# Graph stage of a two-layer graph network: other order of SyncE's transfers, and the second layer's contexts behind the next body's first product

## The chip, the cores and the metric

The kernel runs on one core of one Trainium2 chip. The metric is the device time of one execution, in microseconds (us). The engines of the core run side by side, each through its own instructions in order, and wait for each other on semaphores: TensorE (PE, matrix products; PEld is its weight load), VectorE (DVE), ScalarE (ACT), GpSimd (POOL) and SyncE (SP, which here only issues DMA transfers; its queue is SPq in the rows).

## The reference

128 graphs of 64 nodes with 384 features pass through an attention block (with a residual and a layer norm) and then through two graph layers, again with a residual and a layer norm. The change lies in the graph stage, which computes, for each of the two layers:

```python
u = jnp.einsum('bid,bjd->bij', h, h) / temper
a = jax.nn.softmax(u, axis=-1)
delta = a * adjacency_matrix
attn = delta / (jnp.sum(delta, axis=-1, keepdims=True) + 1e-10)
hl = h @ wl.T + b_l
hs = h @ ws.T + b_s
hr = h @ wr.T + b_r
diag_a = jnp.diagonal(attn, axis1=1, axis2=2)
ctx = jnp.einsum('bij,bjd->bid', attn * upper, hl) + diag_a[..., None] * hs \
      + jnp.einsum('bij,bjd->bid', attn * lower, hr)
mean = ctx.mean(-1, keepdims=True)
var = ctx.var(-1, keepdims=True)
o = (ctx - mean) / jnp.sqrt(var + LN_EPS) * g + beta
h = jax.nn.relu(o)
```

After both layers the stage adds its input and normalises once more.

## The kernel before

The attention block runs first and writes its result to `mid`; the graph stage (`graph_block`) reads it from there. The rows of the trace put the graph stage from about 1500 us to the end.

The graph stage works in 32 steps of 256 tokens: four graphs, as two pairs `g` and two tiles `t` of 128 rows. Work on one step is spread over three bodies of a software pipeline (`pipeline`, L89): in body i, layer 0 works on step a = i, layer 1 on step f = i - 1, the last norm on step e = i - 2, and the input of step n = i + 1 is fetched. Body 0 and 1 and the last three are written out, bodies 2 to 30 are a loop; the last full body is body 31. Every engine has its own `body`, and the order of the calls in it is the order of the work on that engine. No scheduler stands behind it.

What one step of a layer needs, by the names in the code (l is the layer; tiles have it as a number at the end in the code, which the rows leave out):

- `transpose_input` (PE, L1069) turns the input, `copy_input` (ACT, L1178 and L1182) copies it to `hT` and a rounded `hT_hi`, `left_input` (POOL, L1386) makes the remainder `hT_lo`.
- `scores` (PE, L1084), `peaks` (DVE, L1268 and L1270), `exps` (ACT, L1190), `attention` (DVE, L1276 to L1296) make the attention matrix; `transpose_sides` (PE, L1117) and `copy_sides` (ACT, L1197) turn its two triangles into `sT`; `own` is its diagonal.
- `products` (PE, L1107): six products n = 0 to 5, three for each tile t (later, earlier, itself), each of nine matmuls, in three PSUM banks in turn. They wait for `hT_lo`. `add_biases` (DVE, L1309) empties each bank into `side` or `itself`.
- `contexts` (PE, L1131) multiplies `sT` by `side` and needs the first five biased products and the previous use of its banks read.
- `move_itself` (SP, L1019) copies `itself` into `acc` with other partitions, in two halves g of two DMAs each: half 0 after biased product 2, half 1 after biased product 5.
- `sum_context` (DVE, L1317) computes acc = acc * own + contexts. It waits for the contexts and for all four DMAs of `move_itself`. `context_moments` (DVE, L1324 and L1328), `norm_layer` (POOL, L1394 to L1401) and `norm_context` (ACT, L1207) follow.
- For step e: `affine` (POOL, L1408 and L1411), `last_sum` (DVE, L1334 to L1343), `norm_terms` (POOL), `last_norm` (ACT, L1215) and the store.

In a full body PE runs: scores(0), products(0) 0 and 1, transpose_input(1), products(0) 2 to 5, scores(1), transpose_sides(0), products(1) 0 to 2, contexts(0), transpose_input(0) of the next step, products(1) 3 and 4, transpose_sides(1), product(1) 5, contexts(1).

SP runs one list too. A transfer whose wait isn't met holds up all that stand behind it. `load_near` fetches the adjacency tile of a layer and waits until `attention` has used the one before it (the first operation of `attention`, L1276):

```python
def load_near(l, j):
    sp.wait_ge(u_near[l].sem, u_near[l].upto(j - 1))
    sp.wait_ge(consts, 1)
    sp.dma_start(near[l][:, :, :], adj_steps[j]).then_inc(near_loaded[l].sem, 16)
```

Of the kernel before, what the change touches and what calls it, by code (L numbers as in the profile page):

```python
# [83 lines left out]
def latest(j):  # L84

    return min(j + 1, STEPS - 1) if isinstance(j, int) else j + 1
# [797 lines left out]
def graph_block(nc, mid, adj, cols, rows, ident, masks, out, stage, piece_in):  # L884
# [3 lines left out]
    with ctx:  # L888
# [106 lines left out]
        @block.sync  # L995
        def _(sp):
            for s in (m_loaded, res_loaded, *near_loaded, *i_moved, stored):
                sp.sem_inc(s.sem, s.whole)
            sp.dma_start(col[:, :], cols).then_inc(const_in, 16)
            sp.dma_start(idn[:, :], ident).then_inc(const_in, 16)  # L1000
            in_steps = mid.rearrange("(s t p) d -> s p t d", t=TILES, p=P)
            out_steps = out.rearrange("(s t p) d -> s p t d", t=TILES, p=P)
            adj_steps = adj.rearrange("(s t p) n -> s p t n", t=TILES, p=P)

            def load_m(n):
                sp.wait_ge(hT_ready[0].sem, hT_ready[0].upto(n - 1))
                sp.wait_ge(consts, 1)
                sp.dma_start(m_in[:, :, :], in_steps[n]).then_inc(m_loaded.sem, 16)
# [6 lines that stand above are left out]
            def move_itself(l, j, g):  # L1015
                sp.wait_ge(prod_biased[l].sem, prod_biased[l].upto(j, g * MATS + ITSELF))
                sp.wait_ge(c_normed[l].sem, c_normed[l].upto(j - 1))
                for t in range(TILES):
                    sp.dma_start(acc[l][g * NODES:(g + 1) * NODES, t, :], itself[l][t * NODES:(t + 1) * NODES, g, :])\  # L1019
                        .then_inc(i_moved[l].sem, 16)  # L1020

            load_m(0)
            load_near(0, 0)
            sp.dma_start(mask[:, :, :], masks).then_inc(row_in, 16)
            sp.dma_start(row[:, :, :], rows).then_inc(row_in, 16)

            def body(i, a, f, e, n):
                if n is not None:
                    load_m(n)
                if a is not None:  # L1030
                    load_near(1, a)
                if n is not None:
                    load_near(0, n)
                if e is not None:
                    sp.wait_ge(g_summed.sem, g_summed.upto(e - 1))
                    sp.wait_ge(consts, 1)
                    sp.dma_start(m_res[:, :, :], in_steps[e]).then_inc(res_loaded.sem, 16)  # L1037
                if a is not None:
                    move_itself(0, a, 0)
                    move_itself(0, a, 1)  # L1040
                if f is not None:
                    move_itself(1, f, 0)
                    move_itself(1, f, 1)
                if e is not None:
                    sp.wait_ge(g_normed.sem, g_normed.upto(e))
                    sp.wait_ge(consts, 1)
                    sp.dma_start(out_steps[e], result[:, :, :]).then_inc(stored.sem, 16)

            pipeline(sp, body)
            sp.wait_ge(stored.sem, stored.upto(STEPS - 1))  # L1050

        @block.tensor
        def _(pe):
# [34 lines left out]
            def products(l, j, first, end):  # L1088

                if first == 0:  # L1090

                    pe.wait_ge(w_left, L0_PIECES if l == 0 else G_PIECES)
                pe.wait_ge(hT_left[l].sem, hT_left[l].upto(j))
                for n in range(first, end):
                    t, m = n // MATS, n % MATS
                    if n >= 3:

                        pe.wait_ge(prod_biased[l].sem, prod_biased[l].upto(j, n - 3))
                    elif l == 0:
                        pe.wait_ge(prod_biased[1].sem, prod_biased[1].upto(j - 2, n + 3))  # L1100
                    else:
                        pe.wait_ge(prod_biased[0].sem, prod_biased[0].upto(latest(j), n + 3))
                    r = (l * MATS + m) * KC
                    terms = [(k, x, w) for k in range(KC) for x, w in
                             ((hT_hi[l], w_hi), (hT_hi[l], w_lo), (hT_lo[l], w_hi))]
                    for q, (k, x, w) in enumerate(terms):
                        mm = pe.matmul(banks[:, 3 + n % 3, 0:D], x[:, k, t * P:(t + 1) * P], w[:, r + k, :],  # L1107
                                       start=(q == 0), stop=(q == len(terms) - 1))
                    mm.then_inc(prod_ready[l].sem, 1)
# [11 lines left out]
            def contexts(l, j):  # L1121
                pe.wait_ge(sT_copied[l].sem, sT_copied[l].upto(j))
                pe.wait_ge(prod_biased[l].sem, prod_biased[l].upto(j, MATS + EARLIER))
                pe.wait_ge(c_summed[1 - l].sem, c_summed[1 - l].upto(j - 2 if l == 0 else latest(j)))
                pe.sem_inc(passed_pe, 1)
                for m in range(2):
                    for t in range(TILES):
                        rows_ = slice(t * NODES, (t + 1) * NODES)
                        for g in range(2):
                            lanes = slice(g * NODES, (g + 1) * NODES)  # L1130
                            mm = pe.matmul(banks[lanes, 6 + t, 0:D], sT[l][rows_, m, lanes], side[l][rows_, g, m, :],  # L1131
                                           start=(m == 0), stop=(m == 1))
                mm.then_inc(c_ready[l].sem, 1)
# [3 lines left out]
            def body(i, a, f, e, n):  # L1137
                if a is not None:
                    scores(0, a)
                    products(0, a, 0, 2)  # L1140
                if f is not None:
                    transpose_input(1, f)
                if a is not None:
                    products(0, a, 2, 6)
                if f is not None:
                    scores(1, f)
                if a is not None:
                    transpose_sides(0, a)
                if f is not None:
                    products(1, f, 0, 3)  # L1150
                if a is not None:
                    contexts(0, a)
                if n is not None:
                    transpose_input(0, n)
                if f is not None:
                    products(1, f, 3, 5)
                    transpose_sides(1, f)
                    products(1, f, 5, 6)
                    contexts(1, f)

            pipeline(pe, body)

        @block.scalar
# [87 lines left out]
        def _(dve):  # L1251
# [60 lines left out]
            def sum_context(l, j):  # L1312
                dve.wait_ge(c_ready[l].sem, c_ready[l].upto(j))
                dve.wait_ge(i_moved[l].sem, i_moved[l].upto(j))
                dve.wait_ge(u_own[l].sem, u_own[l].upto(j))
                for t in range(TILES):
                    dve.scalar_tensor_tensor(out=acc[l][:, t, :], in0=acc[l][:, t, :], scalar=own[l][:, t:t + 1],  # L1317
                                             in1=banks[:, 6 + t, 0:D], op0=ALU.mult, op1=ALU.add)\
                        .then_inc(c_summed[l].sem, 1)
# [24 lines left out]
                ins.then_inc(g_moments.sem, 1)  # L1344

            def body(i, a, f, e, n):
                if e is not None:
                    sum_context(1, e)
                if a is not None:
                    peaks(0, a)  # L1350
                    add_biases(0, a, 0, 1)
                if e is not None:
                    context_moments(1, e)
                if a is not None:
                    add_biases(0, a, 1, 2)
                    attention(0, a)
                    add_biases(0, a, 2, 6)
                if f is not None:
                    peaks(1, f)
                    add_biases(1, f, 0, 2)  # L1360
                    attention(1, f)
                    add_biases(1, f, 2, 3)
                if a is not None:
                    sum_context(0, a)
                    context_moments(0, a)
                if f is not None:
                    add_biases(1, f, 3, 6)
                if e is not None:
                    last_sum(e)
# [125 lines left out]
```

## Time and profile before

| | |
|---|---|
| median of 3 runs | 2496.45 us (2492.58 to 2497.95) |
| the profiled execution | 2494.02 us |
| its span in the trace | 2492.0 us |
| PE busy over the span | 2315.0 us (93%) |
| DVE busy | 1544.6 us (62%) |
| ACT busy | 1167.8 us (47%) |
| POOL busy | 653.7 us (26%) |

The profile gives busy times of each engine; the sum over the span hides that the two stages differ, so the graph stage is read by itself, in windows and as a timeline of one body. A row of the timeline is one instruction or some merged ones, with start and length, and in brackets the idle time of the engine before it and what ended it. The span of one execution is 2.0 us below its time.

### The profile page before, as it was taken

How to read it: one execution, taken by the hardware profiler on the slowest of the kernel's cores; microseconds unless marked ns; L12 is line 12 of the kernel's file. 1: busy time of each engine (PE TensorE's matmuls, PEld its weight loads, DVE VectorE, ACT ScalarE, POOL GpSimd, SP SyncE). 2: the span in 40 equal slices, each digit the busy share in tenths (PEclk: the TensorE clock that was granted, in tenths of full speed). 3: DMA queues.
4: the chain of work that ended last, by engine and by line, in shares of the span. 5: the costliest groups of instructions: out<-in, count | busy, mean ns of one | idle time of the engine just before them, and what ended most of it. 6: DMA issues, size and time to landing. Idle time of an engine off the chain costs nothing. (4 is left out here: it accounts for less than half of the span.)

```text
span 2492.0 us, 59668 instructions
## 1 busy us (share of the span) xinstructions
PE 2315.0 (93%) x20416; PEld 2164.9 (87%) x20416; DVE 1544.6 (62%) x3521; ACT 1167.8 (47%) x2812; POOL 653.7 (26%) x868
## 2 busy tenths in 40 slices
PE   5999999999999999999999957999999999899995
PEld 5999999999999999999999957787887787777784
DVE  5666566675665656656566544666666666666664
ACT  5555555556555565555555532333333333333332
POOL 1112121121121211212112111344443333443343
PEclk8999999999999999999999978999999999999997
DMA  5011110111111111111011022222222222222222
GB/s 177 20 37 33 31 36 27 37 33 31 31 31 37 33 31 30 33 37 33 24 37 33 24 79 69 59 77 68 67 67 68 72 78 69 67 70 67 70 71 59
DMA packets 118084, 127.83 MB, mean 51 GB/s; under 512 B 36128, under 2 KB 114336, under 8 KB 117792
## 3 DMA queue, kind: packets, MB, share of 16 engines
q1 hardware_dynamic: 118048, 127.37, 17.6%
q8 instruction: 20, 0.33, 0.1%
q14 instruction: 16, 0.13, 0.0%
HBM read 70.44 MB, written 25.17 MB: 38 GB/s over the span
## 5 line engine op out<-in xcount | busy, mean ns | idle before, releaser
L1107 PE MATMUL g_banks<-g_w_hi,g_hT_hi 128*128 128x384 f32 x1152 | 407.9, 354 | 18.2 <-issue 12.3
L730 DVE SCALAR_TENSOR_TENSOR gate<-tanh,half 128x256 f32<-128x256 f32 x384 | 163.5, 426 | 380.8 <-ACT tanh L566 376.8
L1107 PE MATMUL g_banks<-g_w_lo,g_hT_hi 128*128 128x384 f32 x1152 | 392.0, 340 | 0.0
L1107 PE MATMUL g_banks<-g_w_hi,g_hT_lo 128*128 128x384 f32 x1152 | 391.7, 340 | 0.0
L330 PE MATMUL hidden<-x1T_hi,w_hi 128*128 128x256 f32 x1152 | 348.6, 303 | 2.1 <-DVE x1T_lo L722 2.1
L564 ACT ACTIVATE half<-hidden,col 128x256 f32<-128x256 f32 x384 | 182.5, 475 | 343.5 <-PE hidden L330 343.5
L330 PE MATMUL hidden<-x1T_lo,w_hi 128*128 128x256 f32 x1152 | 324.8, 282 | 0.0
L330 PE MATMUL hidden<-x1T_hi,w_lo 128*128 128x256 f32 x1152 | 323.8, 281 | 0.0
L828 POOL TENSOR_SCALAR power<-power 128x2 f32<-128x2 f32 x64 | 14.2, 221 | 1083.9 <-ACT squares L552 1083.9
L456 PE MATMUL y<-w_hi,h_hi 128*128 128x384 f32 x768 | 262.4, 342 | 0.0
L456 PE MATMUL y<-w_hi,h_lo 128*128 128x384 f32 x768 | 259.5, 338 | 0.0
L456 PE MATMUL y<-w_lo,h_hi 128*128 128x384 f32 x768 | 259.2, 338 | 0.0
L1107 PEld LDWEIGHTS g_banks<-g_w_hi,g_hT_hi 128*128 128x128 f32 x1152 | 219.8, 191 | 22.6 <-issue 21.0
L330 PEld LDWEIGHTS hidden<-x1T_hi,w_hi 128*128 128x128 f32 x1152 | 217.0, 188 | 13.5 <-issue 2.5
L1309 DVE TENSOR_TENSOR g_side<-g_banks,g_row 128x384 f32<-128x384 f32 x256 | 139.8, 556 | 136.9 <-PE g_banks L1107 136.8
L1107 PEld LDWEIGHTS g_banks<-g_w_lo,g_hT_hi 128*128 128x128 f32 x1152 | 220.3, 191 | 0.0
L1107 PEld LDWEIGHTS g_banks<-g_w_hi,g_hT_lo 128*128 128x128 f32 x1152 | 218.7, 190 | 0.0
L330 PEld LDWEIGHTS hidden<-x1T_lo,w_hi 128*128 128x128 f32 x1152 | 218.6, 190 | 0.0
L330 PEld LDWEIGHTS hidden<-x1T_hi,w_lo 128*128 128x128 f32 x1152 | 217.3, 189 | 0.0
L1131 PE MATMUL g_banks<-g_side,g_sT 64*64 64x384 f32 x1024 | 117.0, 577 | 79.7 <-DVE g_side L1309 78.6
L566 ACT ACTIVATE tanh<-hidden,col 128x256 f32<-128x256 f32 x384 | 180.5, 470 | 0.0
L330 PE MATMUL work<-xT_hi,w_hi 128*128 128x256 f32 x576 | 160.6, 279 | 14.2 <-DVE xT_lo L656 14.2
(137 smaller groups left out, 5389.4 us busy)
## 6 DMA issues: line engine op xcount, KB each, us to landing
g_acc<-g_itself SPq DMA_DIRECT2D x256, 96.0 KB, 2.7
xT_in<-in_xT SPq DMA_DIRECT2D x32, 384.0 KB, 3.2
x_in<-in_x SPq DMA_DIRECT2D x32, 384.0 KB, 3.1
mid<-normed SPq DMA_DIRECT2D x32, 384.0 KB, 2.5
g_m_in<-mid SPq DMA_DIRECT2D x32, 384.0 KB, 3.3
g_m_res<-mid SPq DMA_DIRECT2D x32, 384.0 KB, 4.0
out<-g_result SPq DMA_DIRECT2D x32, 384.0 KB, 2.5
scratch<-scratch SPq DMA_DIRECT2D x128, 50.0 KB, 1.9
```

The source lines that it names most:

```text
L330: mm = pe.matmul(out, left[u](k), right[w](k), start=(n == 0), stop=(n == len(terms) - 1))
L456: mm = pe.matmul(y[:, t, 0:D], hh[:, c % DEPTH, t * P:(t + 1) * P], ww[:, W2 + c, :], start=(c == 0 and n == 0), stop=(c == FC - 1 and n = ...
L564: act.activation(half[:, c % 2, :], hidden[:, c % 2, 0:STEP], ACT.Identity, bias=col[:, C_B1 + c:C_B1 + c + 1], scale=0.5)
L566: act.activation(tanh[:, c % 2, :], hidden[:, c % 2, 0:STEP], ACT.Tanh, bias=col[:, C_B1 + c:C_B1 + c + 1], scale=0.5).then_inc(h_tanh.sem, 1)
L730: dve.scalar_tensor_tensor(out=gate[:, c % 2, :], in0=tanh[:, c % 2, :], scalar=1.0, in1=half[:, c % 2, :], op0=ALU.add, op1=ALU.mult).the ...
L828: pool.tensor_scalar(power[:, :], power[:, :], 1.0 / D, RMS_EPS, ALU.mult, ALU.add).then_inc(ready.sem, 1)
L1107: mm = pe.matmul(banks[:, 3 + n % 3, 0:D], x[:, k, t * P:(t + 1) * P], w[:, r + k, :], start=(q == 0), stop=(q == len(terms) - 1))
L1131: mm = pe.matmul(banks[lanes, 6 + t, 0:D], sT[l][rows_, m, lanes], side[l][rows_, g, m, :], start=(m == 0), stop=(m == 1))
L1309: dve.tensor_tensor(dst, banks[:, 3 + n % 3, 0:D], row[:, R_BIAS + l * MATS + m, :], ALU.add)\
```

## The change

SP's list in a body was load_m(n), load_near(1, a), load_near(0, n), m_res(e), move_itself(0, a, 0), move_itself(0, a, 1), and then layer 1's moves and the store. It is now load_m(n), m_res(e), move_itself(0, a, 0), load_near(0, n), move_itself(0, a, 1), load_near(1, a), and then the same as before.

On PE, contexts(1) of a step no longer ends its body; it stands in the next body, behind that body's product 0 of layer 0. On DVE, sum_context(1) moves with it, from the start of the body to behind the first biased product. All instructions, shapes and transfers stay as they are in kind and number.

```diff
             def body(i, a, f, e, n):
                 if n is not None:
                     load_m(n)
-                if a is not None:
-                    load_near(1, a)
-                if n is not None:
-                    load_near(0, n)
                 if e is not None:
                     sp.wait_ge(g_summed.sem, g_summed.upto(e - 1))
                     sp.wait_ge(consts, 1)
                     sp.dma_start(m_res[:, :, :], in_steps[e]).then_inc(res_loaded.sem, 16)
                 if a is not None:
                     move_itself(0, a, 0)
+                if n is not None:
+                    load_near(0, n)
+                if a is not None:
                     move_itself(0, a, 1)
+                    load_near(1, a)
                 if f is not None:
                     move_itself(1, f, 0)
                     move_itself(1, f, 1)
...
             def body(i, a, f, e, n):
                 if a is not None:
                     scores(0, a)
-                    products(0, a, 0, 2)
+                    products(0, a, 0, 1)
+                if e is not None:
+                    contexts(1, e)
+                if a is not None:
+                    products(0, a, 1, 2)
                 if f is not None:
                     transpose_input(1, f)
...
                     products(1, f, 5, 6)
-                    contexts(1, f)
...
             def body(i, a, f, e, n):
-                if e is not None:
-                    sum_context(1, e)
                 if a is not None:
                     peaks(0, a)
                     add_biases(0, a, 0, 1)
                 if e is not None:
+                    sum_context(1, e)
                     context_moments(1, e)
```

SP's list in the loop body, before:

```order
L1008 DMA g_m_in<-mid 128x2x384
L1013 ISA
L1013 DMA g_near<-in_adj 128x2x64
L1013 ISA
L1013 DMA g_near<-in_adj 128x2x64
L1035 REGISTER_ALU
L1037 ISA
L1037 DMA g_m_res<-mid 128x2x384
L1016 ISA
L1019 DMA g_acc<-g_itself 64x384 x2
L1016 REGISTER_ALU
L1019 DMA g_acc<-g_itself 64x384 x2
```

and in the changed kernel (ISA and REGISTER_ALU rows are waits and their counters):

```order
L1008 DMA g_m_in<-mid 128x2x384
L1031 REGISTER_ALU
L1033 ISA
L1033 DMA g_m_res<-mid 128x2x384
L1016 ISA
L1019 DMA g_acc<-g_itself 64x384 x2
L1013 ISA
L1013 DMA g_near<-in_adj 128x2x64
L1016 REGISTER_ALU
L1019 DMA g_acc<-g_itself 64x384 x2
L1013 ISA
L1013 DMA g_near<-in_adj 128x2x64
```

The first adjacency load of the list, layer 1's, stood ahead of layer 0's four moves into `g_acc`; it now stands behind them.

PE at the start of the loop body, the difference with numbered buffers (`g_side1` is layer 1's):

```order
 L1107 MATMUL g_banks<-g_w_lo,g_hT_hi0 128x384
 L1107 MATMUL g_banks<-g_w_hi,g_hT_lo0 128x384
-L1100 REGISTER_ALU
+L1123 REGISTER_ALU
+L1124 ISA
+L1131 MATMUL g_banks<-g_side1,g_sT1 64x384 x8
 L1107 MATMUL g_banks<-g_w_hi,g_hT_hi0 128x384
 L1107 MATMUL g_banks<-g_w_lo,g_hT_hi0 128x384
```

Layer 1's contexts now stand between layer 0's product 0 and product 1, and no longer at the end of the body before.

## Rows read from the trace of the kernel before

**Rows 1.** Windows: us, busy (instructions) of PE, PEld, DVE, ACT, POOL, granted clock, DMA

```profile
1600.00:2400.00 800.00, 723.86 (x5445) 632.62 (x5444) 509.32 (x1316) 272.85 (x640) 313.70 (x429) 0.96 0.26 71
2030.50:2059.70 29.20, 26.09 (x208) 23.23 (x210) 19.09 (x50) 10.22 (x24) 11.88 (x17) 1.00 0.25 72
900.00:1200.00 300.00, 300.00 (x2952) 291.39 (x2950) 192.00 (x405) 172.56 (x426) 60.33 (x77) 1.00 0.11 31
```

**Rows 2.** Timeline of DVE, last_sum of the first and of the thirtieth step

```profile
1581.91 0.95 DVE L1334 SCALAR_TENSOR_TENSOR g_last<-g_normed,g_m_res 128x768 f32<-128x768 f32 x1
...
2448.73 0.96 DVE L1334 SCALAR_TENSOR_TENSOR g_last<-g_normed,g_m_res 128x768 f32<-128x768 f32 x1
```

**Rows 3.** Waits of PE, 1530 to 2485 us: in total, times, longest

```profile
PE g_banks L1131 <- DVE g_side L1309: 78.6, 30, 3.0
PE g_banks L1107 <- POOL g_hT_lo L1386: 5.8, 8, 0.9
```

**Rows 4.** Timeline of PE (start, length), end of a body and start of the next

```profile
2020.92 1.52 PE L1131 MATMUL g_banks<-g_side,g_sT 64*64 64x384 f32 x16
...
2030.53 1.52 PE L1131 MATMUL g_banks<-g_side,g_sT 64*64 64x384 f32 x16 [2.31 <-DVE g_side L1309]
2031.98 0.92 PE L1084 MATMUL g_banks<-g_hT 128*64 128x64 f32 x24
2033.79 0.44 PE L1107 MATMUL g_banks<-g_w_hi,g_hT_hi 128*128 128x384 f32 x1 [0.88 <-POOL g_hT_lo L1386]
```

**Rows 5.** Timeline of DVE over the same place

```profile
2019.92 0.28 DVE L1276 TENSOR_TENSOR g_att<-g_att,g_near 128x128 f32<-128x128 f32 x1
...
2022.14 0.55 DVE L1309 TENSOR_TENSOR g_itself<-g_banks,g_row 128x384 f32<-128x384 f32 x1
2026.86 1.14 DVE L1317 SCALAR_TENSOR_TENSOR g_acc<-g_acc,g_own,g_banks 128x384 f32<-128x384 f32 x2 [4.17 <-DMA g_acc<-g_itself]
2027.92 1.01 DVE L1324 BATCH_NORM_STATS2 g_stats<-g_acc 128x6 f32<-128x384 f32 x2
...
2030.21 0.55 DVE L1309 TENSOR_TENSOR g_itself<-g_banks,g_row 128x384 f32<-128x384 f32 x1
2030.67 0.95 DVE L1334 SCALAR_TENSOR_TENSOR g_last<-g_normed,g_m_res 128x768 f32<-128x768 f32 x1
...
2033.52 1.14 DVE L1317 SCALAR_TENSOR_TENSOR g_acc<-g_acc,g_own,g_banks 128x384 f32<-128x384 f32 x2 [0.45 <-DMA g_acc<-g_itself]
```

**Rows 6.** Waits of SP's queue, 1530 to 2485 us

```profile
SPq L1013 <- DVE g_att L1276: 377.9, 31, 23.5
```

**Rows 7.** Timeline of SP's queue in that body

```profile
2020.36 0.98 SPq L1013 DMA_DIRECT2D g_near<-in_adj  x2
2021.67 0.37 SPq L1037 DMA_DIRECT2D g_m_res<-mid  x1
2022.23 9.65 SPq L1019 DMA_DIRECT2D g_acc<-g_itself  x8
```

**Rows 8.** Timeline of DVE, biased products 2 and 5 of layer 0 in that body

```profile
2011.09 0.56 DVE L1309 TENSOR_TENSOR g_itself<-g_banks,g_row 128x384 f32<-128x384 f32 x1
...
2015.04 0.56 DVE L1309 TENSOR_TENSOR g_itself<-g_banks,g_row 128x384 f32<-128x384 f32 x1 [1.03 <-PE g_banks L1107]
```

**Rows 9.** The chain that ended last, two products of layer 1 (18 matmuls)

```profile
2045.44 3.20 PE g_banks L1107 x18
```

**Rows 10.** Timeline of POOL: norm terms of layer 0, left_input, last norm's terms

```profile
2029.49 0.19 POOL L1394 TENSOR_SCALAR g_rstd<-g_moments 128x2 f32<-128x2 f32 x1 [12.14 <-DVE g_moments L1328]
...
2030.94 0.76 POOL L1401 TENSOR_SCALAR g_offset<-g_offset 128x2 f32<-128x2 f32 x1 [0.20 <-POOL g_offset L1398]
2031.67 1.82 POOL L1386 TENSOR_TENSOR g_hT_lo<-g_hT,g_hT_hi 128x768 fp32r<-128x768 f32 x1
...
2035.03 0.22 POOL L1401 TENSOR_SCALAR g_f_offset<-g_f_offset 128x2 f32<-128x2 f32 x1 [0.20 <-POOL g_f_offset L1398]
```

**Rows 11.** Timeline of ACT: the end of exps in the next body

```profile
2037.07 0.19 ACT L1190 ACTIVATION_READ_ACCUMULATOR g_att<-g_banks,g_shift 128x1 f32 x1
```

## The prediction

> **What bounds the kernel now.** I read the windows first, to see how far TensorE is from its own work. In the attention stage PE is busy all the time and has its full clock [rows 1]. In the graph stage it is busy 723.86 of 800 us at a granted clock of 0.96, so the graph stage is where time can be had. A body there lasts 29.89 us: the last_sum of step 0 starts at 1581.91 and that of step 29 at 2448.73, 29 bodies later, 866.82 us [rows 2]. The body from 2030.5 to 2059.7 ran at clock 1.00 throughout and took 29.2 us, of which PE worked 26.09 and stood 3.1 [rows 1]. So a mean body loses 3.1 us standing and 29.89 - 29.2 = 0.7 to 0.8 us to stretches at half clock (1.2 instead of 2.4 GHz).
>
> The waits of PE say where it stands: 78.6 us in 30 waits, 2.6 each, before contexts (L1131) until VectorE has biased a product; and up to 0.9 in some bodies before the first product, until POOL has made hT_lo [rows 3]. The timeline shows that wait ending at 2030.53 after 2.31 us, so PE was through with product 5 of layer 1 at 2028.22 [rows 4]. VectorE was late because it had itself stood for 4.17 us, from 2022.69 to 2026.86, in sum_context(0), for the DMAs into g_acc [rows 5]. Contexts(0) had ended at 2020.92 + 1.52 = 2022.44 [rows 4]: the sums lacked nothing but those DMAs. And the DMAs were late because SP issued none before 2022.23, though layer 0's biased products 2 and 5 were there at 2011.65 and 2015.60 [rows 7, 8]. SP stood at load_near(1), whose wait is the first operation of attention(1), at 2019.92 [rows 5]; its queue waits there 377.9 us in 31 bodies [rows 6]. The chain is: attention(1), SP's list, the DMA, sum_context(0), the biases of layer 1, contexts(1). It also delays the norm of layer 0 and with it POOL's hT_lo for the next step.
>
> **Part 1, SP's order.** Layer 0's moves now stand ahead of load_near(1). Half 0 goes when bias 2 is done. Half 1 waits for bias 5, in the row at 2015.60. Two issues take 0.5 us each (eight came within 9.65 us, waits included), and from a biased product 5 to the sums that its DMA releases the trace shows 2033.52 - 2030.76 = 2.8 us [rows 5, 7]. The moves are then down by 2018.4, and sum_context(0) is free at 2022.69, when VectorE arrives: 4.2 us earlier, with 4.3 us of cover. What is late next is VectorE's own arrival; contexts(0) end 0.25 before it. The adjacency load and m_res are moved past each other and past the moves: each is wanted a body or half a body later (attention(1) of the next body, last_sum at its end), and the store and layer 1's moves stay behind attention(1) as they were. I cost these at nothing; their cover is over 10 us.
>
> Take the end of product 5 of layer 1 as zero (2028.22). The sums start at -5.5 instead of -1.4. With the moments they hold VectorE for some 2.4 us, so to -3.1, and the last two biases are then bound by PE: bias 4 is done before product 5 ends, bias 5 at +0.5. The wait of 2.6 us before contexts has no cause left, wherever contexts stand.
>
> **Part 2, the contexts and sums of layer 1 in the next body.** After zero PE now has scores(0), 0.92 us [rows 4], and reaches product 0 of the next step at +0.95. That product needs hT_lo. The chain from the start of sum_context(0) to that product took 2033.79 - 2026.86 = 6.93 us [rows 4, 5], which from -5.5 gives +1.4. Before, contexts(1) (1.45 us) stood ahead of scores and would have covered this; now they stand behind product 0, so up to 0.5 us of waiting is left. But the chain held one row that it need not hold: POOL's last small operation took 0.76 at 2030.94 where the same operation took 0.22 at 2035.03 [rows 10]. It ended (2031.70) when VectorE's L1334 (to 2031.62) did [rows 5]. In the new order last_sum starts at +0.5 and that operation is through at about -1.2, so it should cost 0.22. The wait is then 0.5 - 0.54, nothing. I take nothing and keep 0.5 for the range.
>
> The Trainium skill (GPSIMD Engine Reference, section 1, Specifications) says that GpSimd's memory interface is shared with VectorE and contended by vector instructions with two SBUF inputs. L1334 is one, so the row agrees. By that rule the 0.54 goes; without it a body keeps the 0.5.
>
> One more change of pattern on PE (scores to products and contexts to products, where contexts to scores was one) I set at 0.1 us: the first matmul after such a change lasts 0.44 [rows 4] where 18 in a row take 3.20, or 0.18 each [rows 9], some of it overlapped. Bounds: 0 and 0.25.
>
> The new waits. (a) sum_context(1) stands behind bias 0 and wants the contexts at about 0.95 + 1.6 + 1.5 = +4.1 and its DMAs at 0.5 + 2.8 = +3.3. Behind it on VectorE are the moments, bias 1 (product 4 of layer 0 wants its bank) and attention(0). (b) exps(0) on ACT stands behind last_norm: before, it ended (2037.26) 6.6 us after last_sum started [rows 5, 11], so now at +7.1. VectorE gets to attention(0) at 4.1 + 2.4 + 0.5 = +7.0, and bias 2 follows 2.7 later (2019.92 to 2022.69 [rows 5]), +9.8. Product 5 of layer 0 wants that bank at 4.1 + 1.6 + 0.6 + 3 x 1.6 = +11.1: cover 1.3 us. (c) POOL does the norm of layer 1 before left_input(1). It now gets its input at 4.1 + 2.6 = +6.7 and is through 2.2 later, at +8.9. Product 0 of layer 1 comes at 11.1 + 1.6 + 0.9 + 0.3 = +13.9, and left_input takes 1.82 and 0.3 to release PE, so it may start at +11.8: cover 2.9 us. (d) VectorE has 19.09 us of work in a body [rows 1], so it doesn't become the bound at 26.
>
> **The clock.** With 3 us of standing in a body the granted clock is 0.96 over the stage; where PE never stands it is 1.00 for 300 us on end [rows 1]. With the stand gone I take the clock as held, and the 0.75 us with it.
>
> **The sum.** A body becomes 26.09 + 0.1 = 26.2 us, against 29.89: 3.7 less. Bodies 1 to 30 have this, 30 x 3.7 = 111. In body 31 what follows hangs on sum_context(0) itself, 4.2. Body 0, the fill and the drain stay. 2494.0 - 115 = 2379. The median of the runs is 2.4 above the profiled execution; with it I say 2381.
>
> **Rivals.** First, the clock isn't held: a body keeps the half-clock stretches it has now, 0.75 us x 31 = 23 us, and perhaps the 0.5 as well, 15 us. 2404, at worst 2419. For it: graph bodies have many short changes of pattern that the attention stage lacks. Against it: the body from 2030.5 still had a stand of 0.88 and one of 2.3 and ran at 1.00 [rows 1, 4]. The Trainium skill (TensorE: Matmul & The Clock Gate, section on PSUM-queue depth-cycling) describes a kernel whose clock swings because PE idles briefly between groups; no run here shows that yet.
>
> Second, one of the covers (b) or (c) isn't there, because a chain of four engines is later than single rows say: 1 to 2 us in each body, 31 to 62 us. 2412 to 2443. The cover of (b) is only 1.3 us.
>
> Third, slower than before: layer 1's norm blocks POOL. Its place is sum_context(1), whose DMAs (half 1 of move_itself(1)) are issued last in SP's list, just behind product 5. It decides when they land so late that left_input(1) starts after +11.8, and it beats the whole gain 3.7 us later: the landing would have to slip from +3.3 to 4.1 + 2.9 + 3.7 = +10.7. Each us beyond costs 31 us, so a landing at +11.7 gives 2527. Against it: only one slow transfer in each body would do this, and both rows of that wait (0.45 us) show it landing in time.
>
> Fourth, SP's new order doesn't release the moves, since something else in the list holds them (m_res or the wait on the previous norm). PE's wait stays: within 5 us of 2496. Against it: m_res was issued at once, 0.3 us behind the adjacency loads [rows 7].
>
> **The numbers.** Forecast 0.72 (2381, its own range 2366 to 2396); clock not held 0.12; a cover missing 0.10; no effect 0.02; slower 0.04. The low end is a body at 26.0 with shorter chains on POOL, 31 x 3.9 = 121, and 7 us for what runs differ by. The high end takes in the clock rival and the near end of the second. Range 2366 to 2414. A measurement here can tell 0.2%, 5 us, from no change. Faster 0.94, same 0.02, slower 0.04.
>
> **What would show it.** Right: PE's waits on g_side before L1131 gone; SP's wait on g_att still long but with the g_acc moves in two pairs ahead of it; DVE's wait for the DMA before layer 0's sums gone; bodies of 26.2 us; clock 1.00 over the graph stage. Wrong: a wait of PE for hT_lo before products of layer 1 (c) or for g_itself before product 5 (b); half-clock stretches in full bodies; a DMA wait before layer 1's sums that has grown.

## The result, and the profile after

| | median | range | runs |
|---|---|---|---|
| before, same comparison | 2497.2 us | 2492.58 to 2498.34 | 4 |
| changed | 2383.9 us | 2383.62 to 2384.34 | 4 |

The ratio is 0.955, with a 95% interval of 0.9533 to 0.9566: 113 us less. The forecast was 2381, in a range of 2366 to 2414.

The profiled execution has a span of 2382.1 us, against 2492.0. The windows of the changed kernel answer to [rows 1] (us, busy time of PE, PEld, DVE, ACT and POOL with counts, granted clock, DMA share, GB/s):

```profile
1600.00:2300.00 700.00, 699.75 (x5461) 614.88 (x5455) 514.63 (x1315) 272.13 (x643) 303.59 (x431) 1.00 0.29 81
```

In this window PE stands for 0.25 of 700 us, and the clock is 1.00 where it was 0.96. The last_sum rows, in place of [rows 2] (timeline of DVE):

```profile
1581.46 0.95 DVE L1337 SCALAR_TENSOR_TENSOR g_last<-g_normed,g_m_res 128x768 f32<-128x768 f32 x1
...
2313.63 0.95 DVE L1337 SCALAR_TENSOR_TENSOR g_last<-g_normed,g_m_res 128x768 f32<-128x768 f32 x1
```

They are 28 bodies apart: 732.17 / 28 = 26.15 us a body, against 29.89. PE's waits between 1530 and 2370 us answer to [rows 3]; all that is left lies in the fill and the drain:

```profile
PE g_banks L1107 <- issue: 6.4, 2, 4.6
PE g_banks L1084 <- ACT g_hT L1185: 5.3, 1, 5.3
```

The waits of SP's queue over the same stretch, in place of [rows 6]:

```profile
SPq L1019 <- DVE g_itself L1312: 270.1, 96, 8.9
SPq L1047 <- ACT g_result L1218: 136.2, 31, 4.4
SPq L1013 <- DVE g_att L1279: 105.7, 31, 3.4
```

SP still stands at load_near(1) in each body, since it waits there for attention(1) as before, but it comes there later and stands for 3.4 us (105.7 / 31), where it was 377.9 / 31 = 12.2 on average and 23.5 at most. Its queue in one body shows the moves in front (L1019 twice, L1013 is load_near; timeline of SP, [rows 7]):

```profile
2009.51 1.11 SPq L1019 DMA_DIRECT2D g_acc<-g_itself  x2
2010.85 0.40 SPq L1013 DMA_DIRECT2D g_near<-in_adj  x1
2012.93 1.10 SPq L1019 DMA_DIRECT2D g_acc<-g_itself  x2
2017.68 0.38 SPq L1013 DMA_DIRECT2D g_near<-in_adj  x1
```

and VectorE goes from bias 2 of layer 1 into the sums of layer 0 with no idle time, where [rows 5] had 4.17 us:

```profile
2019.44 0.55 DVE L1312 TENSOR_TENSOR g_itself<-g_banks,g_row 128x384 f32<-128x384 f32 x1
2020.02 1.14 DVE L1320 SCALAR_TENSOR_TENSOR g_acc<-g_acc,g_own,g_banks 128x384 f32<-128x384 f32 x2
```

POOL's chain to hT_lo, in place of [rows 10], and PE behind it:

```profile
2024.10 0.23 POOL L1403 TENSOR_SCALAR g_offset<-g_offset 128x2 f32<-128x2 f32 x1 [0.20 <-POOL g_offset L1400]
2024.29 1.84 POOL L1388 TENSOR_TENSOR g_hT_lo<-g_hT,g_hT_hi 128x768 fp32r<-128x768 f32 x1
```

```profile
2025.45 0.92 PE L1084 MATMUL g_banks<-g_hT 128*64 128x64 f32 x24
2026.38 0.44 PE L1107 MATMUL g_banks<-g_w_hi,g_hT_hi 128*128 128x384 f32 x1
```

The small operation takes 0.23 again, not 0.76, and hT_lo ends at 2026.13, 0.25 before product 0 starts. The profile shows no wait there; the next section finds a small one.

### The profile page after: what moved, and what is told of

It reads as the page before. It is cut to its first block and busy times, and to the rows that moved or that the text cites. A ratio compares the mean times of both kernels' runs of the same rounds, so it can differ in the third digit from the quotient of the medians.

```text
span 2382.1 us, 59642 instructions
## 1 busy us (share of the span) xinstructions
PE 2288.9 (96%) x20416; PEld 2145.6 (90%) x20416; DVE 1550.7 (65%) x3521; ACT 1168.0 (49%) x2812; POOL 638.4 (27%) x868
## 5 line engine op out<-in xcount | busy, mean ns | idle before, releaser
L736 DVE TENSOR_TENSOR h_lo<-gate,h_hi 128x256 fp32r<-128x256 f32 x384 | 161.3, 420 | 4.8 <-ACT h_hi L572 0.9
```

The lines of the kernel that those rows point to most:

```text
L736: dve.tensor_tensor(h_lo[:, c % DEPTH, :], gate[:, c % 2, :], h_hi[:, c % DEPTH, :].bitcast(F32), ALU.subtract)\
```

## The experiments

Each is told against the kernel named with it. "Body" is the distance of two last_sum rows in its trace.

**SyncE's order alone, and contexts alone.** The first has only the changed SP list; PE and VectorE stay as before:

```diff
                 if n is not None:
                     load_m(n)
-                if a is not None:
-                    load_near(1, a)
-                if n is not None:
-                    load_near(0, n)
...
                     move_itself(0, a, 0)
+                if n is not None:
+                    load_near(0, n)
+                if a is not None:
                     move_itself(0, a, 1)
+                    load_near(1, a)
```

> SyncE's new order alone; PE and VectorE keep the order of before (contexts(1) end their body, sum_context(1) opens VectorE's). Theory (the whole gain is the order of the transfers): the wait before contexts goes, contexts(1) stand ahead of scores and cover POOL's chain, one change of pattern less in the body. Bodies of 26.0 to 26.15 us, clock 1.00, 2380 to 2385 us. Rival (both parts are needed, the contexts hide the wait for VectorE's biases): the wait before L1131 stays at 1 us or more a body, 2415 us or more.

Measured: 2373.55 us (ratio 0.9508, 0.9495 to 0.9521), bodies of 25.83 us, clock 1.00. The wait before contexts is gone without moving them. I had expected the changed kernel's time or a little less; it is 9 us faster.

The second is the changed kernel with the SP list of before:

```diff
                 if n is not None:
                     load_m(n)
+                if a is not None:
+                    load_near(1, a)
+                if n is not None:
+                    load_near(0, n)
...
                     move_itself(0, a, 0)
-                if n is not None:
-                    load_near(0, n)
-                if a is not None:
                     move_itself(0, a, 1)
-                    load_near(1, a)
```

> Contexts and sums of layer 1 moved as in the changed kernel, SyncE's order as before. Theory: the wait for the DMAs into g_acc before layer 0's sums stays, hT_lo still comes 5.6 us after the last product, and only scores (0.9 us) stand ahead of it, so PE waits 4.6 us there instead of 2.3 + 0.9, with 1.5 us of contexts no longer used as cover. Bodies of 30.6 us at full clock, with half-clock stretches some 31.4: 2520 to 2550 us, slower than before. Rival (moving the contexts takes the wait away by itself): 78 us less than before, about 2420 us.

Measured: 2600.32 us (1.0407, 1.0387 to 1.0427), 104 us slower than before. PE's waits from 1495 us on, and its windows:

```profile
PE g_banks L1107 <- POOL g_hT_lo L1388: 148.8, 30, 5.6
```

```profile
1600.00:2300.00 700.00, 593.69 (x4261) 509.15 (x4260) 395.68 (x1017) 211.56 (x498) 247.00 (x332) 0.91 0.23 63
```

The place is the expected one, 5.0 us a body before product 0 where 4.6 was worked out. The time is 50 us above the expectation, and the clock, which fell to 0.91, accounts for most of it: bodies last 33.5 us, of which 26.15 + 5.0 leave 2.4, where the expectation had 0.8 for half-clock stretches. So the second part of the change brings nothing by itself: the contexts were cover for POOL's chain, and it gives the cover up.

**Which transfer.** Only load_near(1) moves; load_near(0) and m_res stay ahead of the moves:

```diff
                 if n is not None:
                     load_m(n)
-                if a is not None:
-                    load_near(1, a)
                 if n is not None:
                     load_near(0, n)
...
                     move_itself(0, a, 0)
                     move_itself(0, a, 1)
+                    load_near(1, a)
```

> As before, but SyncE's load_near(1) put behind both halves of move_itself(0); load_near(0) and m_res stay ahead of them. Theory (the one transfer that waits for attention(1) is the culprit): load_near(0) waits for an operation that is over before biased product 2, so this is as good as the whole new order without the contexts' move, within 2 us of 2373.5. Rival (the finer interleaving in the list matters): slower than that by 10 us or more.

Measured: 2372.86 us (0.951, 0.9495 to 0.9526), bodies of 25.83 us. One line moved is the whole gain.

**Where the changed kernel loses 9 us to SyncE's order alone.** It was run again beside these:

> The changed kernel itself, on the same chip as the others of this call, so that differences of a few us can be read. Every theory: 2384 us, as measured.

Measured: 2382.37 us, bodies of 26.15. A version with contexts(1) between scores and product 0:

```diff
                     scores(0, a)
-                    products(0, a, 0, 1)
                 if e is not None:
                     contexts(1, e)
                 if a is not None:
-                    products(0, a, 1, 2)
+                    products(0, a, 0, 2)
...
                     peaks(0, a)
-                    add_biases(0, a, 0, 1)
                 if e is not None:
                     sum_context(1, e)
+                if a is not None:
+                    add_biases(0, a, 0, 1)
+                if e is not None:
                     context_moments(1, e)
```

> As the changed kernel, but contexts(1) stand between scores(0) and product 0 of the next body (VectorE: peaks, sum_context(1), bias 0, moments, bias 1). Theory: contexts and scores lie side by side, so a body has one change of pattern less than the changed kernel (product 0 takes 1.82 us there, product 1 1.76, where 1.59 is usual), and POOL's chain is covered by 1.45 us more. 0.1 to 0.2 us a body, 3 to 5 us less than the changed kernel: 2379 to 2381. Rival (PE's sum doesn't depend on the order): the same as the changed kernel, within 1 us.

Measured: 2374.33 us (0.9513, 0.95 to 0.9526), bodies of 25.83. The direction was right and the size twice what I had said. The chain that ended last shows the pieces of a body (start, us, engine and line, matmuls). Of the changed kernel, run again:

```profile
2025.58 1.83 PE g_banks L1107 x9
2027.41 1.45 PE g_banks L1131 x16
2028.86 1.77 PE g_banks L1107 x9
...
2031.29 6.36 PE g_banks L1107 x36
```

and of SyncE's order alone, with the start of its product 0 from PE's timeline:

```profile
2023.23 3.37 PE g_banks L1107 x18
...
2027.26 6.28 PE g_banks L1107 x36
```

```profile
2022.32 0.92 PE L1084 MATMUL g_banks<-g_hT 128*64 128x64 f32 x24
2023.16 0.44 PE L1107 MATMUL g_banks<-g_w_hi,g_hT_hi 128*128 128x384 f32 x1
```

Two products with contexts between them take 1.83 + 1.77 = 3.60, side by side 3.37: 0.23 more. But each piece is counted from the end of the one before, so the 0.23 holds a later start of product 0 as well: from the start of scores to product 0 pass 0.93 us there (2025.45 to 2026.38) and 0.84 here. That leaves 0.14 for the break itself and 0.09 for the start. The next four products take 0.08 more in the changed kernel. The three make 0.31 of the 0.32 us of the body.

Is the 0.09 a wait for hT_lo that shows no idle time? More work on that chain tells. Two more bn_stats, into a spare tile, follow the moments of layer 0 (l == 0), first in the changed kernel, then in SyncE's order alone:

```diff
                     dve.bn_stats(stats[l][:, t, :], acc[l][:, t, :]).then_inc(c_stats[l].sem, 1)
+                    if l == 0:
+                        for r in range(1):
+                            dve.bn_stats(spare[:, 1 * t + r, :], acc[l][:, t, :])
```

> The changed kernel with two more bn_stats (about 1.0 us of VectorE) in the moments of layer 0, written to a spare tile: work added. Theory: hT_lo reaches PE 0.09 us late already, so the chain sums, moments, norm, left_input has no cover left and passes on 0.9 to 1.0 us a body: about 30 us more, 2411 to 2415, if the clock holds at a stand of 1 us. Rival (the chain has cover): 2384.

Measured: 2404.56 us (0.9638, 0.9622 to 0.9654), bodies of 26.87 us, clock 1.00, and in PE's waits (1600 to 2300 us), then POOL and PE in one body:

```profile
PE g_banks L1108 <- POOL g_hT_lo L1392: 18.8, 26, 0.7
```

```profile
2009.50 1.82 POOL L1392 TENSOR_TENSOR g_hT_lo<-g_hT,g_hT_hi 128x768 fp32r<-128x768 f32 x1
2011.59 0.44 PE L1108 MATMUL g_banks<-g_w_hi,g_hT_hi 128*128 128x384 f32 x1 [0.72 <-POOL g_hT_lo L1392]
```

> The same two bn_stats added to SyncE's order alone, where contexts(1) stand ahead of scores. Theory: their 1.45 us cover the chain (hT_lo ends 1.6 us before product 0), 1.0 is absorbed: 2374 to 2377. Rival (VectorE's work counts, not its place): 30 us more, as in the changed kernel.

Measured: 2376.51 us (0.9523, 0.9507 to 0.9539), bodies of 25.83 or 25.87, no wait of PE. The same 0.92 us of work costs 0.72 a body where contexts stand behind product 0, and next to nothing in the loop where they stand ahead of scores. The 0.2 that is missing from the 0.92 isn't cover: VectorE makes it up itself, since the two aggregations behind the moments take 0.23 instead of 0.42.

The distance from the end of hT_lo to the start of product 0 settles the rest. With the work added, where the profile shows PE waiting for hT_lo, it is 0.26 us in each of 25 bodies (these rows, being rounded, give 0.27). In the changed kernel, where the profile shows no wait, it is the same 0.26 in each of 25 bodies. In SyncE's order alone it is 1.63 (hT_lo ends at 2021.54, product 0 starts at 2023.16), and 0.90 with the work added:

```profile
2019.70 1.84 POOL L1386 TENSOR_TENSOR g_hT_lo<-g_hT,g_hT_hi 128x768 fp32r<-128x768 f32 x1
```

So hT_lo releases product 0 in every body of the changed kernel: it has no cover on that chain, and the 0.09 is that wait.

**The break itself.** Contexts(1) behind product 1, next to transpose_input(1):

```diff
-                    products(0, a, 0, 1)
+                    products(0, a, 0, 2)
                 if e is not None:
                     contexts(1, e)
-                if a is not None:
-                    products(0, a, 1, 2)
...
-                    add_biases(0, a, 0, 1)
+                    add_biases(0, a, 0, 2)
                 if e is not None:
                     sum_context(1, e)
                     context_moments(1, e)
                 if a is not None:
-                    add_biases(0, a, 1, 2)
                     attention(0, a)
```

> As the changed kernel, but contexts(1) stand behind product 1 of layer 0, next to transpose_input(1), so that they break no row of products (VectorE: biases 0 and 1, then the sums). It splits the 0.32 us a body by which the changed kernel is behind the order of SyncE alone. Theory (0.23 of it is the break between product 0 and 1, 0.09 the wait for hT_lo that the rows hide): bodies of 25.92 us, about 2376. Rival (all of it is hT_lo, which contexts no longer cover): 26.15 us, 2382 to 2384.

Measured: 2384.88 us (0.9563, 0.9545 to 0.9582), bodies of 26.27. Neither theory. Its chain:

```profile
2026.66 3.40 PE g_banks L1107 x18
2030.07 1.45 PE g_banks L1131 x16
2031.52 0.81 PE g_banks L1069 x6
2032.32 6.53 PE g_banks L1107 x36
```

The two products are down from 3.60 to 3.40. But transpose_input(1) takes 0.81 behind contexts, where the changed kernel's takes 0.66 behind a product, so only 0.05 came back from the move. The wait for hT_lo stays (0.26 again), and the four products that follow take 6.53 instead of 6.36: VectorE reaches bias 2 later, and product 5 wants that bank. Bias 2 ends at 2036.95 there and product 5 starts at 2037.00, again with no idle time shown.

Two more versions go on from the one with contexts behind scores. The first moves transpose_sides(1) out of the row of products:

```diff
-                    products(1, f, 3, 5)
+                    products(1, f, 3, 6)
                     transpose_sides(1, f)
-                    products(1, f, 5, 6)
```

> Contexts behind scores, as before in this study, and transpose_sides(1) moved from between products 4 and 5 to behind product 5, next to scores(0). Theory (a break of a row of products costs about 0.2 us): bodies of 25.6 us, 2366 to 2368. Rival (the cost was a wait, and breaks cost nothing): 25.83 us, 2373.

The second also moves transpose_input(1) ahead of product 0:

```diff
+                if f is not None:
+                    transpose_input(1, f)
                 if a is not None:
-                    products(0, a, 0, 2)
-                if f is not None:
-                    transpose_input(1, f)
-                if a is not None:
-                    products(0, a, 2, 6)
+                    products(0, a, 0, 6)
```

> The same, and transpose_input(1) moved from between products 1 and 2 of layer 0 to ahead of product 0: sides, scores, contexts, transpose_input in one piece, then six products. Theory: one more break less, bodies of 25.4 us, 2360 to 2363, below every kernel so far. Rival (the input of layer 1 isn't ready: norm_context(0) is through only 0.7 us ahead): a stand before L1069 of up to 1 us, 2373 to 2400.

Measured: 2392.62 us (0.9592, 0.9573 to 0.9611) with bodies of 26.51, and 2391.15 us (0.9588, 0.9572 to 0.9604) with bodies of 26.41. Both have this wait of PE (1600 to 2300 us; the row is of the second, and the first has the same figures at L1198):

```profile
PE g_banks L1084 <- ACT g_sT L1196: 15.2, 27, 0.6
```

My expectation missed a dependency. Layer 1's turned sides lie in the same PSUM bank as the scores of layer 0, so scores wait until ACT has copied them: 0.56 us a body, which product 5 had covered. It leaves 25.83 + 0.56 = 26.39 against 26.51, so the break that was saved gave nothing in the body's sum. A general price for a break, which my expectations rested on, doesn't exist in these rows: 0.14 between products 0 and 1, nothing gained for the sides, 0.1 for transpose_input(1).

**The covers of the new waits.** Six more bn_stats in the moments of layer 1, in the changed kernel:

```diff
+                    if l == 1:
+                        for r in range(3):
+                            dve.bn_stats(spare[:, 3 * t + r, :], acc[l][:, t, :])
```

> The changed kernel with six more bn_stats (2.8 us of VectorE) in the moments of layer 1, whose output goes to a spare tile: work added. It tests the cover of the new waits. By the rows of the changed kernel bias 2 ends 1.0 us before PE wants its bank for product 5, and POOL's left_input(1) has some 2.3: so 1.8 us a body pass on, at product 4 and 5 of layer 0, 56 us more, about 2440 with the clock held, up to 2460 if it falls. Rival (the covers are larger, as the 2.9 us of the norm's path says, and the wait is not at product 5): within 10 us of 2384.

Measured: 2432.73 us (0.9756, 0.9739 to 0.9772), bodies of 27.63, clock 1.00, and the wait at the expected place:

```profile
PE g_banks L1108 <- DVE g_itself L1313: 22.3, 25, 0.9
```

2.8 us of work cost 1.48 a body. The difference, 1.3, isn't the cover, because bias 2 wasn't 2.8 later. From the sums of layer 1 to the end of bias 2 pass 5.70 us in the changed kernel (2029.92 to 2035.62) and 8.14 with the work added (2024.31 to 2032.45), 2.44 more:

```profile
2029.92 1.14 DVE L1320 SCALAR_TENSOR_TENSOR g_acc<-g_acc,g_own,g_banks 128x384 f32<-128x384 f32 x2
2035.06 0.56 DVE L1312 TENSOR_TENSOR g_itself<-g_banks,g_row 128x384 f32<-128x384 f32 x1
2036.70 0.34 PE L1107 MATMUL g_banks<-g_w_hi,g_hT_hi 128*128 128x384 f32 x1
```

```profile
2024.31 1.14 DVE L1321 SCALAR_TENSOR_TENSOR g_acc<-g_acc,g_own,g_banks 128x384 f32<-128x384 f32 x2
2031.89 0.56 DVE L1313 TENSOR_TENSOR g_itself<-g_banks,g_row 128x384 f32<-128x384 f32 x1
2032.50 0.44 PE L1108 MATMUL g_banks<-g_w_hi,g_hT_hi 128*128 128x384 f32 x1 [0.89 <-DVE g_itself L1313]
```

Product 5 starts 0.05 behind the end of bias 2 when it waits for it, and 1.08 behind it in the changed kernel, so the cover was 1.08 - 0.05 = 1.03, as the rows of the changed kernel had said (1.0) and not 1.3 as in the prediction. 2.44 - 1.03 = 1.41 is nearly all of the 1.48.

**What a stand costs besides itself.** Six more bn_stats in the moments of layer 0, the diff of above with range(3):

> The changed kernel with six more bn_stats (2.8 us) in the moments of layer 0, output to a spare tile: one stand of some 2.6 us in each body, before product 0. It asks what a stand costs besides itself. With two of them the body grew by 0.73 us and the clock stayed at 1.00. Theory (the half-clock stretches of the kernel before came from its stands of 2.3 to 3 us): the clock falls under 0.98 over the stage, bodies of 29.1 to 29.5 us, 2475 to 2490. Rival (the clock holds at a single stand of this length): bodies of 28.7 us, 2460 to 2465, clock 1.00.

Measured: 2532.05 us (1.0153, 1.0133 to 1.0173), bodies of 31.09. Windows and waits of PE (1600 to 2300 us), then POOL and VectorE in one body:

```profile
1600.00:2300.00 700.00, 626.19 (x4606) 543.98 (x4605) 485.86 (x1237) 228.63 (x538) 271.49 (x355) 0.94 0.24 67
```

```profile
PE g_banks L1108 <- POOL g_hT_lo L1392: 73.8, 22, 3.4
```

```profile
2022.19 1.01 POOL L1404 TENSOR_TENSOR g_offset<-g_moments,g_rstd 128x2 f32<-128x2 f32 x1
2023.40 0.22 POOL L1407 TENSOR_SCALAR g_offset<-g_offset 128x2 f32<-128x2 f32 x1 [0.19 <-POOL g_offset L1404]
```

```profile
2022.20 0.95 DVE L1341 SCALAR_TENSOR_TENSOR g_last<-g_normed,g_m_res 128x768 f32<-128x768 f32 x1
```

The clock did fall, to 0.94, and the body is longer than either theory had it. Two things were added to the 2.6 us that the extra work should have cost. The chain is late enough to meet last_sum again, and POOL's small operation takes 1.01 instead of 0.20 beside it, so the stand is 73.8 / 22 = 3.35. And behind the stand PE runs at half clock, a granted clock of 0.50 from 2026.5 to 2029.5 (its chain):

```profile
2025.65 2.57 PE g_banks L1108 x9
2028.22 2.29 PE g_banks L1132 x16
```

against 1.83 and 1.45 at full clock: 1.58 us. 26.15 + 3.35 + 1.58 = 31.08, against the 31.09 that was measured.

## Why the prediction was right

**What bounds it.** Right. The chain from attention(1) over SP's list and the DMA to VectorE's biases is shown by its one link: moving load_near(1) alone takes the whole wait away (2372.86), and with the old list VectorE's wait for layer 0's DMAs stays, at up to 5.1 us, though contexts stand elsewhere (2600.32).

**Part 1.** Right in place and size: the sums of layer 0 start when VectorE arrives, the waits of PE for g_side are gone, and what is late next is VectorE's arrival.

**Part 2.** The sign was right (it costs), the size not: 0.1 us a body was taken, and 0.32 was measured, 9 us in all. Of it 0.14 is the break, which was taken at 0.1 with bounds of 0 and 0.25. 0.09 is a wait for hT_lo, which I had worked at 0 to 0.5 and taken as nothing. 0.08 is the four products, which no term had. I also took PE's busy time in the body from 2030.5, 26.09 us, as its floor. With no stand in the body the same work takes 25.83. 0.07 of the 0.26 is the window itself: contexts start at 2030.53 and again at 2059.63, so it is longer than a body. The other 0.19 is lost around its two waits and in the same four products (6.54 from start to start against 6.46), and why is open. The two terms that were mis-sized, 26.09 for 25.83 and 0.1 for 0.32, nearly cancel, and 26.2 met 26.15. That the forecast came so close to the time is luck in part: it is better than its terms.

**The 0.54 us.** Right. POOL's operation takes 0.23 where last_sum isn't beside it. It takes 0.76 again with the old list and contexts moved (2022.67, with last_sum at 2022.40), and another small one of its chain took 1.01 in the run with six more bn_stats. Since the changed kernel has no cover on that chain, it would by this have stood some 0.5 us a body longer without it. The Trainium skill (GPSIMD Engine Reference, section 1, Specifications) says that GpSimd's SBUF interfaces are shared with VectorE and contended by vector instructions with two SBUF inputs. These rows agree, and so does the one in the last section, where last_sum is the slower of the two.

**The clock.** Right: it is 1.00 from 1600 to 2300 us, so the 0.7 to 0.8 us a body came back. So the first rival (clock not held) fell. A stand of 0.7 or 0.9 us a body left it at 1.00, one of 3.35 in each body took it to 0.94, stands of 5.0 to 0.91, and before, with 2.6 and up to 0.9, it was 0.96.

**The covers.** (b) was worked out at 1.3 us and is 1.0: bias 2 ends 10.1 us after the zero, where 9.8 was worked out. (c) at 2.9 wasn't reached; hT_lo of layer 1 ends at 2011.00, 2.28 ahead of its product 0, which by the 0.26 leaves 2.0. The second rival had a real mechanism, product 5 waiting for bias 2, but not in this kernel. The third, slower by layer 1's late DMAs, and the fourth, no effect, have nothing for them: no wait of VectorE for the DMAs into g_acc is left in the loop.

**The sum.** 29 bodies gave 109.2 us: from the first last_sum to the thirtieth pass 866.82 us before and 757.61 now (the thirtieth starts at 2339.07). The very first scores of the stage, ahead of anything that the change touches, came 4.4 us later in the profiled execution of the changed kernel (1502.32 against 1497.90), and the scores of body 1 still 3.0 later (1523.99 against 1520.95). The spans differ by 109.9; counted from the scores of body 1 it is 112.9, so 3.7 us come from the rest of fill and drain. I had given 115, with 3.7 for body 1 and 4.2 for body 31. I didn't follow the last 2 us further.

## What to carry to other kernels

When an engine waits for a DMA, look at what stood ahead of it in the issuing engine's list, and what that waited for: here one prefetch with a wait, placed first, delayed four urgent copies, and moving one line gave 4.9%. Before moving a piece of work out of a gap, ask which other chain it was covering; the contexts' move cost 104 us with the old list and 9 with the new one. And test each part of a change alone: the better kernel here (2372.86 and 2373.55 us) is the change with half of it left out.

## What the runs showed of the hardware

- A GpSimd operation and last_sum, a vector instruction with two SBUF inputs, delay each other. POOL's operation on 128x2 elements took 1.01 us instead of 0.20 beside last_sum (0.95) and ended 0.05 behind it. Which of the two pays isn't settled by the order of starts: that operation starts 0.01 before its last_sum. In the run with two more bn_stats it was last_sum that took 1.61, when it started behind POOL's hT_lo, and it ended 0.82 behind that:

```profile
2010.53 1.61 DVE L1341 SCALAR_TENSOR_TENSOR g_last<-g_normed,g_m_res 128x768 f32<-128x768 f32 x1
```

- PE can lose 0.1 us to a wait without idle time in the trace. Two distances show it: from start to start (0.93 against 0.84 us), and from the end of what releases it to its start, which is the same 0.26 us in the bodies where the profile shows the wait and in those where it doesn't. Why four products take 6.36 in one order and 6.28 in another stays open; the difference is spread over all four.
- A break in a row of products cost 0.14 us at one place, and saving one at another gained nothing. What decides it wasn't found.
